# A two-layer convolution kernel on one core: the first layer's row-shifted operand written by DMA instead of VectorE copies, with loads and two inverse transforms moved

### Which function is being tuned?

```python
def _gn(v, G=16, eps=1e-5):                       # groups of 2 channels, over the image
    ...
    return ((g - m) / jnp.sqrt(s + eps)).reshape(v.shape)

# layer 0: 1x1 convolution of (x, difference down, difference right), plus 32 x 32 modes of an FFT
dh = jnp.concatenate([x[:, :, 1:, :] - x[:, :, :-1, :], zrow], axis=2)
dw = jnp.concatenate([x[:, :, :, 1:] - x[:, :, :, :-1], zcol], axis=3)
diff_out = jnp.einsum('bchw,oc->bohw', jnp.concatenate([x, dh, dw], axis=1), conv_w) + conv_b
xf = jnp.fft.rfft2(x, axes=(-2, -1))
...                                               # modes mixed over channels: top, bot
fno_out = jnp.fft.irfft2(out_ft, s=(H, W), axes=(-2, -1))
# layer 1: 3 x 3 convolution, padding 1
x = x + _L0_conv_ref(_gn(x), ...)
x = x + _L1_conv_ref(_gn(x), weight, bias)
```

### Which lines change?

In the first layer the displaced rows of `mid` are written by DMA, issued by SyncE, two transfers a chunk (three where the ring wraps). Partitions 32 to 63 of that operand, which the first layer never reads, are left out. The second layer's copies stay on VectorE. The loads of chunks 0 to 3 of an image move: they were issued in the second layer two images ahead, and are now issued in the first layer one image ahead, between the shifts of chunks 7 and 8; the loads of chunks 12 to 15 now both stand at the start of the first layer. Of the four inverse transforms (modes to `gi`) that were spread over the second layer, two now come right before it on TensorE, and VectorE takes them between the first copies of the second layer.

```diff
-INV = (2, 5, 8, 11)
+INV = (-1, -1, 4, 9)
+INV_HI = (1, 2, 7, 12)
...
+        def shifts(k):
+
+            g0 = GC * (k % RING)
+            i = 1 if k == 0 else 0
+            r = [(mid[0][0:32, :, g0 + i:g0 + GC, :], win[0][0:32, :, g0 + i:g0 + GC, :])]
+            if k % RING < RING - 1:
+                r.append((mid[0][64:128, :, g0 + 1:g0 + GC + 1, :], win[0][64:128, :, g0:g0 + GC, :]))
+            else:
+                r.append((mid[0][64:128, :, g0 + 1:GR, :], win[0][64:128, :, g0:GR - 1, :]))
+                r.append((mid[0][64:128, :, 0:1, :], win[0][64:128, :, GR - 1:GR, :]))
+            return r
...
 # SyncE
                 if m < 2:
                     wait(sp, xe_in[m], 64 * b)
                     step_over()
-                    wait(sp, o_st[m], 64 * (4 * (b - 2) + 1))
...
+            def shift(b, k):
+                wait(sp, conv[0], 2 * NC * b + 2 * (k - RING + 1) + 1)
+                step_over()
+                sp.wait_ge(lo_out, made(0, b, k)[0] + 1)
+                for dst, src in shifts(k):
+                    sp.dma_start(dst, src).then_inc(mid_in[k % RING], 16)
...
             def body(b, par, more, inverts):
-                load(b, par, NC // 2 - 1)
+                for m in (6, 7):
+                    load(b, par, m)
+                shift(b, 7)
+                if more:
+                    for m in range(2):
+                        load(b + 1, 1 - par, m)
+                shift(b, 8)
                 if inverts:
                     sp.wait_ge(inv_ps, IP * (b + 2))
                     load_modes(sp, b + 2)
-                sp.wait_ge(skewed[0], NC * b + NC)
+                for k in range(9, NC):
+                    shift(b, k)
+                sp.wait_ge(conv[0], 2 * NC * b + 2 * (NC - RING) + 1)
                 sp.dma_start(mid[0][0:32, :, 0:1, :], win[0][96:128, :, GR - 1:GR, :]).then_inc(below0, 16)
+                if more:
+                    for k in range(EC):
+                        shift(b + 1, k)
                 for m in range(NC // 2):
                     store(b, par, m)
-                    if inverts and m in (1, 2):
-                        load(b + 2, par, m - 1)
-                    if more and m > 2:
+                    if more and 3 <= m < 7:
                         load(b + 1, 1 - par, m - 1)
+                    if more and m >= 5:
+                        shift(b + 1, m - 1)
...
 # ScalarE
-                    if inverts and k - 3 in INV:
-                        invert(b + 2, INV.index(k - 3), par)
+                    if inverts and k in INV_HI:
+                        invert(b + 2, INV_HI.index(k), par)
...
 # VectorE: every skew(0, ...) is gone, and
                 for k in range(RING - 1):
                     if more and k + 1 < EC - 1:
                         evacuate(0, b + 1, k + 1, 1 - par)
-                    skew(1, b, k)
+                    skew(b, k)
+                    if inverts and k:
+                        invert(b + 2, k - 1, par)
...
 # TensorE
-                if k < NC:
-                    pe.wait_ge(skewed[a], NC * b + k + 1)
+                if a == 1 and k < NC:
+                    pe.wait_ge(skewed, NC * b + k + 1)
+                if a == 0 and k < NC:
+                    pe.wait_ge(mid_in[k % RING], 16 * len(shifts(k)) * (NC // RING * b + k // RING + 1))
...
                     layer0(b + 1, p, 1 - par)
-                    if p in (1, 2):
-                        mean(b, p - 1)
+                    if p == 1:
+                        mean(b, 0)
+                        mean(b, 1)
...
+                if inverts:
+                    invert(b + 2, 0)
+                    invert(b + 2, 1)
                 for p in range(2 * NC):
                     layer1(b, p)
```

More of the change, by code:

```diff
@@ L741, in images @@
         lo_out = sem("win_lo")
+        mid_in = [sem(f"mid_in{i}") for i in range(RING)]
         below0 = sem("below0")
-        skewed = [sem("skewed0"), sem("skewed1")]
+        skewed = sem("skewed1")
         edged = sem("edged1")
@@ L790, in made, with skews @@
             return 32 * b + c, c % 2
-        def skews(a, k):
+        def shifts(k):
[8 more added lines that the diff above has]
+            return r
+        def skews(k):
             slot = k % RING
             g0 = GC * slot
-            i = 1 if a == k == 0 else 0
-            r = [(mid[a][0:64, :, g0 + i:g0 + GC, :], win[a][0:64, :, g0 + i:g0 + GC, :])]
+            r = [(mid[1][0:64, :, g0:g0 + GC, :], win[1][0:64, :, g0:g0 + GC, :])]
             if slot < RING - 1:
-                r.append((mid[a][64:128, :, g0 + 1:g0 + GC + 1, :], win[a][64:128, :, g0:g0 + GC, :]))
+                r.append((mid[1][64:128, :, g0 + 1:g0 + GC + 1, :], win[1][64:128, :, g0:g0 + GC, :]))
             else:
-                r.append((mid[a][64:128, :, g0 + 1:GR, :], win[a][64:128, :, g0:GR - 1, :]))
-                r.append((mid[a][64:128, :, 0:1, :], win[a][64:128, :, GR - 1:GR, :]))
+                r.append((mid[1][64:128, :, g0 + 1:GR, :], win[1][64:128, :, g0:GR - 1, :]))
+                r.append((mid[1][64:128, :, 0:1, :], win[1][64:128, :, GR - 1:GR, :]))
             return r
@@ L844, in body @@
                     load_modes(sp, b + 2)
-                sp.wait_ge(skewed[0], NC * b + NC)
+                for k in range(9, NC):
+                    shift(b, k)
+                sp.wait_ge(conv[0], 2 * NC * b + 2 * (NC - RING) + 1)
                 sp.dma_start(mid[0][0:32, :, 0:1, :], win[0][96:128, :, GR - 1:GR, :]).then_inc(below0, 16)
+                if more:
+                    for k in range(EC):
+                        shift(b + 1, k)
                 for m in range(NC // 2):
                     store(b, par, m)
-                    if inverts and m in (1, 2):
-                        load(b + 2, par, m - 1)
-                    if more and m > 2:
+                    if more and 3 <= m < 7:
                         load(b + 1, 1 - par, m - 1)
+                    if more and m >= 5:
+                        shift(b + 1, m - 1)
             load(0, 0, 2)
             load(0, 0, 3)
+            shift(0, 0)
+            shift(0, 1)
             sp.wait_ge(inv_ps, IP)
             load_modes(sp, 1)
[L859 to L862, removed]
+            load(0, 0, 4)
+            load(0, 0, 5)
+            for k in range(2, 7):
+                shift(0, k)
             turns(sp, body)
@@ L994, in row_statistics, with skew, statistics @@
                 last.then_inc(bn_out, 1)
-            def skew(a, b, k):
-                dve.wait_ge(lo_out, made(a, b, k)[0] + 1)
-                for to, of in skews(a, k):
+            def skew(b, k):
+                dve.wait_ge(lo_out, made(1, b, k)[0] + 1)
+                for to, of in skews(k):
                     last = nc.vector.tensor_copy(to, of)
-                last.then_inc(skewed[a], 1)
-            def statistics(b, more, meanwhile):
+                last.then_inc(skewed, 1)
+            def statistics(b, meanwhile):
                 m = LINKS * b
@@ L1011, in statistics @@
                 nc.vector.tensor_tensor(mc[:], mv[:, 0:1], b3p[:], ALU.subtract).then_inc(mean_in, 1)
-                if more:
-                    skew(0, b + 1, 2)
                 dve.wait_ge(mean_in, 2 * b + 1)
@@ L1041, in body @@
                     row_statistics(b, k, par)
[L1042 to L1045, removed]
                     if inverts and k == 2 * EC:
@@ L1051, in first_of_next @@
                         evacuate(0, b + 1, 0, 1 - par)
-                        skew(0, b + 1, 3)
-                statistics(b, more, first_of_next)
+                statistics(b, first_of_next)
                 nc.vector.memset(mid[1][64:128, :, 0, :], 0.0).then_inc(edged, 1)
@@ L1064, in body @@
                     if k + RING - 1 < NC:
-                        skew(1, b, k + RING - 1)
-                    elif more and k < NC - 1:
-                        skew(0, b + 1, k + 4 - (NC - RING + 1))
+                        skew(b, k + RING - 1)
                     if inverts and k in INV:
@@ L1076, in _ @@
             constant_mode(1)
-            for k in range(RING - 1):
-                skew(0, 0, k)
             for k in range(EC - 1):
@@ L1081, in _ @@
                 row_statistics(0, k, 0)
-                if k == 0:
-                    skew(0, 0, RING - 1)
             for i in range(IP):
                 invert(1, i, 1)
-            for k in range(EC, EC + RING - 2):
-                skew(0, 0, k)
             turns(dve, body)
```

### Where does the old version spend its time?

One profiled execution on the slowest core, in us unless ns is written; L12 is line 12 of the kernel. 1 busy time (PEld: TensorE's weight loads), 2 busy tenths in 40 slices (PEclk: granted clock), 3 DMA queues, 4 the chain that ended last, 5 costly groups with the idle time before them and its releaser, 6 DMA issues.

```text
span 3535.5 us, 100423 instructions
## 1 busy us (share of the span) xinstructions
PE 2824.3 (80%) x40520; PEld 1775.0 (50%) x40520; DVE 2897.7 (82%) x5744; ACT 2132.8 (60%) x2593; POOL 1652.0 (47%) x648
## 2 busy tenths in 40 slices
PE   3767767743338999898898999889889989899897
PEld 3766666642213545545454554545455454545545
DVE  7999999945459788988889798887979888888875
ACT  5888888858726555555455555545555554555544
POOL 4777777730044444444444444434444443444533
PEclk9777677775569999999999999999999999999998
DMA  6666666636571728355372826436282644628154
GB/s 197 203 201 203 197 199 200 208 62 129 119 128 29 161 51 186 71 129 119 81 168 44 187 66 134 112 89 151 61 187 52 148 109 92 137 63 192 42 128 97
DMA packets 491724, 453.34 MB, mean 128 GB/s; under 512 B 45141, under 2 KB 488917, under 8 KB 491222
## 3 DMA queue, kind: packets, MB, share of 16 engines
q1 hardware_dynamic: 491222, 446.36, 52.8%
HBM read 294.73 MB, written 142.61 MB: 124 GB/s over the span
## 4 chain that ended last, share of the span: by engine, by line
issue 30%; POOL 23%; PE 8%; DVE 7%; ACT 1%; DMA 1%; SPq 0%; POOLq 0%; ACTq 0%; DVEq 0%
POOL im_win L873 23%; PE ps L1156 5%; DVE im_mid L1000 3%; DVE im_x L985 1%; DVE im_bs L992 1%; PE ps L1137 1%; PE ps L1129 1%; PE ps L1121 1%; DMA im_x<-in_x_dram 1%; PE ps L1172 0%; DVE im_gi L971 0%; ACT im_win L917 0%; DVE im_xe L985 0%; POOLq L872 0%; ACT im_hn L914 0%
## 5 line engine op out<-in xcount | busy, mean ns | idle before, releaser
L873 POOL TENSOR_TENSOR im_win<-im_hn,im_win 128x1024 f16<-128x1024 f32 (+1 forms) x512 | 1101.6, 2154 | 1405.5 <-ACT im_win L917 1396.9
L1156 PE MATMUL ps<-im_mid,im_lw 128*32 128x512 f16 x9792 | 1092.6, 382 | 175.1 <-DVE im_mid L1000 140.3
L1000 DVE COPY im_mid<-im_win 64x2080 f16<-64x2080 f16 (+2 forms) x1152 | 935.9, 822 | 195.9 <-POOL im_win L873 187.8
L1156 PE MATMUL ps<-im_win,im_lw 128*32 128x512 f16 x9216 | 1085.3, 396 | 0.0
L1156 PEld LDWEIGHTS ps<-im_mid,im_lw 128*32 128x32 f16 x9792 | 667.5, 99 | 585.6 <-DVE im_mid L1000 170.4
L258 POOL TENSOR_TENSOR sp_lo<-sp_xt,sp_hi 128x2048 f16<-128x2048 f32 x128 | 522.1, 4079 | 225.6 <-DVE sp_hi L411 187.6
L917 ACT CAST im_win<-im_hn 128x1024 f16<-128x1024 f32 (+1 forms) x512 | 536.9, 1049 | 16.2
L908 ACT ACTIVATE im_hn<-im_x,im_scc 128x1024 f32<-128x1024 f32 x192 | 238.7, 1243 | 500.3 <-PE ps L1137 360.1
L985 DVE SCALAR_TENSOR_TENSOR im_x<-ps,im_q,im_x 128x1024 f32<-128x1024 f32 x384 | 492.7, 1283 | 54.7 <-PE ps L1156 43.5
L1156 PEld LDWEIGHTS ps<-im_win,im_lw 128*32 128x32 f16 x9216 | 467.2, 100 | 3.3
L1137 PE MATMUL ps<-im_win,im_lw 128*64 128x512 f16 x1536 | 436.8, 393 | 9.1 <-DVE im_mid L1000 9.1
(11 more groups left out here) (128 smaller groups left out, 3663.5 us busy)
## 6 DMA issues: line engine op xcount, KB each, us to landing
sp_xt<-in_x_dram SPq DMA_DIRECT2D x128, 1024.0 KB, 5.9
im_x<-in_x_dram SPq DMA_DIRECT2D x384, 256.0 KB, 5.2
out_dram<-im_x SPq DMA_DIRECT2D x384, 256.0 KB, 4.5
im_xe<-in_x_dram SPq DMA_DIRECT2D x128, 256.0 KB, 5.3
out_dram<-im_xe SPq DMA_DIRECT2D x128, 256.0 KB, 3.9
modes<-sp_xi SPq DMA_DIRECT2D x256, 32.0 KB, 4.2
modes_scratch<-mx_g SPq DMA_DIRECT2D x16, 512.0 KB, 8.4
im_gm<-modes_scratch SPq DMA_DIRECT2D x32, 256.0 KB, 6.4
```

The lines of the kernel that those rows point to most:

```text
L873: nc.gpsimd.tensor_tensor(win[a][:, 1, g0:g0 + GC, X0:X0 + W + 1 - a], hn[h][:, :, 0:W + 1 - a], win[a][:, 0, g0:g0 + GC, X0:X0 + W + 1 - ...
L1000: last = nc.vector.tensor_copy(to, of)
L1156: last = nc.tensor.matmul(ps[32 * j:32 * j + 32, bank, W * at:W * (at + count)], lw1[:, wl, j, dx, :], rhs, start=(dx == wl == xl == at == 0),
```

### How fast was the old version?

| What | Value |
|---|---|
| median of three runs | 3539.17 us (3531.57 to 3541.42) |
| the profiled execution | 3537.35 us, span 3535.5 us |
| PE busy | 2824.3 us (80%) |
| DVE busy | 2897.7 us (82%) |
| ACT busy | 2132.8 us (60%) |
| POOL busy | 1652.0 us (47%) |
| DMA | 453.34 MB, mean 128 GB/s |
| copies `mid<-win` on DVE, both layers | 935.9 us busy, 1152 copies |

### Faster or slower?

The kernel now needs 7.7% more time.

The changed kernel takes 3809.33 us (median of four runs, 3809.06 to 3811.71) against 3539.96 us: ratio 1.0768, 95% interval 1.0749 to 1.0786. It is 270 us slower.

What follows compares the result with a forecast made beforehand. TensorE was taken to set the first layer's pace, VectorE the second's. A cost of 11 us an image less a gain of 8, over some 15 images, made about 45 us slower: 3580 us, range 3430 to 3690.

Steps and rivals of the forecast that it cites:

- a cost of 11 us an image: First layer: TensorE stands 3 us at the shift of chunk 7 and 6 to 9 us at that of chunk 8.
- a gain of 8: Layer boundary and second layer: copies leave VectorE and two inverse transforms move beside the statistics, 8 us an image.
- the limit of the second layer: VectorE sets the second layer's pace: TensorE waits 92.6 us for its copies, some 9 us an image.
- the two copies that leave the chain of the statistics: Layer boundary: two chunks of copies, 2 x 1.4 us, leave the statistics chain.
- the wait at chunk 7: First layer: its shift, behind two loads and the shift of chunk 6, lands near 2023, wanted at 2020.06; 3 us.
- At chunk 8: First layer: its shift waits behind two more loads, eight transfers, 8 to 12 us; TensorE stands 6 to 9 us.
- 11.96 us for eight transfers: SyncE's queue in the image shown: time the transfers of the next two loads take, to 2018.7 us.
- The inverse transforms beside the statistics: Layer boundary: two inverse transforms, 2.46 us each on VectorE, move beside the statistics, part of the 8 us gain.

### Why the prediction had the right sign and the wrong size

The kernel became 270 us slower (3809.33 against 3539.96 us); 45 us slower was forecast, with at most 3690 us in the range. The main cause is that bulk loads stand in SyncE's one DMA queue ahead of the row shifts (the displaced rows, now written by DMA) that TensorE needs next. With the same sixteen load transfers issued two behind each shift instead of in lumps of eight ahead of the shifts of chunks 7 and 8, the kernel took 3609.88 us: 199 of the 270 us are the lumps.

The forecast was a cost of 11 us an image less a gain of 8, over 15 images. The first layer became 17 us longer an image (25 in image 1) and the second stayed as it was. So of the 225 us by which the forecast missed, about 120 (15 x 8) are the gain that did not come, and the rest is the cost that was put too low.

- **The step that failed: a gain of 8 us an image.** The prediction took VectorE for the limit of the second layer, from 92.6 us of waits on its copies. The second layer took 83.0 us an image before and 82.7 after, though VectorE lost 305 us of work. With the first layer's displaced rows not made at all the second layer took 83.2 us, and the whole gain was 58 us: 3.3 us an image in the first layer, about what was forecast for the two copies that leave the chain of the statistics (2.8 us), and 14 us in image 1. In the second layer VectorE was the last link of a chain, not its limit: late in the layer it waits for GpSimd, GpSimd for ScalarE, and ScalarE for the next image's load (5.59 us in one image before, 3.03 in one after), whose issue follows the store of the eighth chunk in both kernels. TensorE stands there 4.75 us in the one and 5.62 in the other. That the load is the limit is read from these timelines; no run moved it.
- **The cost, right in its mechanism.** The prediction had the loads hold up the shifts of chunks 7 and 8, and TensorE with them. In the image looked at, TensorE stood 8.08 us at the first and 5.96 us at the second (means of images 2 to 15: 7.8 and 5.8). With only the second lump moved out of the first layer (image 1 apart) the kernel took 3712.13 us, with it spread inside the layer 3700.95 us: each of the two lumps is worth about 100 us. The Trainium skill, "DMA: Bandwidth & Descriptors", section "Queues, rings and completion order", says that each DMA engine takes the descriptors of a queue in ring order; the trace agrees, since the shift of chunk 7, issued by 1959.4 us behind two loads, landed at 1967.6.
- **The term mis-sized: the wait at chunk 7, 3 us forecast, 8 us measured.** (At chunk 8, 6 to 9 us were forecast and 5.96 measured.) It was reckoned from the time that SyncE needs to issue the loads, plus a short landing. That time, 11.96 us for eight transfers, was itself read too long: the row joins two loads, at 2006.73 (2.84 us) and 2015.76 us (2.93 us), and SyncE issued nothing in between. In the changed kernel SyncE issued eight transfers in 4.2 us and the shift in time; the shift then sat 8 us in engines with a share of 0.99 to 1.14 at 217 to 229 GB/s, working off the transfers before it. The queue's backlog in bytes was the size to take, not the issue time: the eight transfers ahead are 2.1 MB, some 9.5 us at 220 GB/s (an estimate from these rows). Two shorter waits (1.35 and 1.48 us, at the shifts of chunks 5 and 6) were not foreseen. Together this image waited 16.9 us for shifts; 11 were forecast.
- **Left out: the clock after a wait.** After the 5.96 us wait the granted clock was 0.50 (1.2 of 2.4 GHz) from 1979 to 1984 us, and the next half chunk took 3.67 us against 1.97 at the full clock. After the 8.08 us wait the next half chunk took 2.78 us. That is 2.5 us an image in these two half chunks alone.
- **The inverse transforms beside the statistics, worth nothing.** Moved alone they gave 3536.57 against 3538.73 us (ratio 0.9997, 0.9982 to 1.0012). They fill TensorE's wait before the second layer, but ScalarE and VectorE must take them just when they make that layer's first chunks. In the changed kernel TensorE waits 3.5 us for a copy there instead.
- **Not by itself the speed of a shift by DMA.** Once the loads were through, TensorE ran chunk after chunk at 1.97 us a half without a wait, on shifts by DMA alone (DMA share 0.38). With the loads spread, 71 us over before remain: 4 us an image and 15 in image 1. In image 1 the shift of chunk 2 stands 9.78 us behind loads issued ahead of the loop, and in the images after it the longest waits, up to 3.3 us, are at a shift behind the load of the modes, so a part of this is the same cause. For the rest, the DMA engines at a share of 1.03 to 1.12 for 40 of a first layer's 78 us point at the 102 MB added; it was not isolated, and the cause of that rest stays open.

The moved loads also cost where no shift by DMA is involved. On the kernel before they made 3585.22 us, because the load of the modes came behind them. VectorE, full in that layer, then fell behind and worked beside GpSimd operations that slowed its copies (2.72 us against 1.39), and TensorE waited for these.

### What carries over to other kernels?

A short transfer that an engine waits for should not stand behind bulk loads in the same queue: count the bytes ahead of it and divide by the rate of full DMA engines (about 220 GB/s here), and set the loads between the needed transfers, a few at a time. Before work is taken off an engine, follow its wait back to what that one waits for; a run that simply leaves the work out shows the most that its removal can win (58 us here) before anything is built. Work put into an idle stretch of TensorE also reaches the engines that must drain it, and can hold up what they owe TensorE next. And look into a row of a timeline that joins several transfers before its length is taken for work: it may hold a pause.

### What did the runs show of the hardware that was not expected?

- The queue takes transfers faster than the engines move them: eight of 256 KB were issued in 4.2 us, and one issued after them landed 8 us later. The load of chunks 0 to 3 landed a median 11.2 us after issue, 5.3 before the change.
- The granted clock fell to 0.50 of full speed after waits of 6 us, and an idle hole thus cost more than its length.
- VectorE's two copies of a chunk took 1.40 us at 2031.00 and 3.20 us at 2026.57, where a GpSimd operation ran at the same time (from 2026.69). The Trainium skill, "SBUF — State Buffer", section "Who interferes with whom", says that copies in VectorE's two-port mode and GpSimd exclude each other; these rows agree.

```profile
2026.57 3.20 DVE L1033 COPY im_mid<-im_win 64x2080 f16<-64x2080 f16 x2 [1.28 <-POOL im_win L906]
...
2031.00 1.40 DVE L1033 COPY im_mid<-im_win 64x2080 f16<-64x2080 f16 x2
...
2026.69 2.51 POOL L906 TENSOR_TENSOR im_win<-im_hn,im_win 128x1024 f16<-128x1024 f32 x1 [0.16 <-ACT im_win L950]
```
